# Value projections and heads' loads rearranged around the start of the attention loop of a decoder layer

## The chip, the cores and the metric

One core of a Trainium2 chip. The metric is device microseconds of one execution of the whole program.

## The reference

One decoder layer on x (4 batches, 1024 rows, 256 columns, fp32): self-attention with 16 heads of 16 columns, cross-attention to 64 context rows, and a mixture of small expert networks; after each, a residual and a layer norm. Only the first part matters here:

```python
qkv = jnp.einsum('bnc,cd->bnd', x, w_qkv).reshape(B, N, 3, NUM_HEADS, HEAD_DIM)
q, k, v = (qkv[:, :, 0], qkv[:, :, 1], qkv[:, :, 2])
q, k = _apply_rope(_rmsnorm(q, q_scale), _rmsnorm(k, k_scale))
attn = jax.nn.softmax(jnp.einsum('bqhd,bkhd->bhqk', q * HEAD_DIM ** -0.5, k), axis=-1)
out = jnp.einsum('bhqk,bkhd->bqhd', attn, v).reshape(B, N, C)
```

## The kernel before

The program runs in four phases, each a block in which every engine has its own instruction stream and semaphores order them. The first, `attention_phases`, computes the self-attention; the others (cross-attention, routing, combining) are not touched.

**Pairs.** The 4096 rows of x are cut into 16 *pairs* of two 128-row tiles, four pairs to a batch. For a pair p, TensorE multiplies x by w_qkv: 512 columns of Q and K (`project_qk`, L327) and 256 of V, each in two accumulating matmuls per tile u. The Q and K columns are copied to `raw` (ScalarE L570 in the prologue), V to `vall` (ScalarE L572, in the loop VectorE L722, `v_copy`). Then `squares` (ScalarE L578, in the loop GpSimd L921), VectorE's `product` with the cosine table (L660), GpSimd's two products with the sine table and its sum (L922, L924, L928), VectorE's `mean_square` (L665), the inverse root (L670 and L65 to L71, 12 small dependent operations) and `normalised` (L677). TensorE transposes the result (`turn_parts`, L339), and it is split in a high and a low fp16 part (`high_part` L585 on ScalarE in the prologue, L690 on VectorE in the loop; `low_part` L683 on VectorE).

**Stacks.** SP stores the parts in DRAM (`store_parts`, L228, four DMAs a pair, semaphore `parts_written`) and loads them back in another layout, the stacks `kst` and `qst` (`load_stacks`, L210, 16 DMAs a call), in which 64 partitions hold four combinations of parts of one head. A stack has 8 *pair heads* (two heads of opposite parity on 128 partitions) and 1024 columns for a batch. `high_part(p)` overwrites the parts and so waits until the stores of pair p − 1 have landed.

**Groups.** The loop goes over 16 groups i, four heads (two pair heads) of one batch each; groups 0 to 3 are batch 0. A group has 16 steps, each with two score tiles (`scores`, L394) and two exponentials on ScalarE (L601, 128x1024 each). After every odd step TensorE does the value products of two steps (`values`, L408, `vall` as weights); after every even step there is a slot for one other job (`between`). With p = i + 5, group i works on pair p in its slots: step 0 and 6 project Q and K, 2 and 4 transpose pair p − 1, 8 and 12 transpose the output (L415), step 10 projects V. That is so for groups 0 to 10; then all 16 pairs are projected.

**Prologue.** Pairs 0 to 4 are projected before the loop, Q, K and V together, and pairs 0 to 3 transposed and stored. TensorE's order is fixed by hand: project(p + 1), then the transposes of p. SP, too, has a hand-written queue, which it works through in order, and a wait in it holds up all that is behind: the stores of pairs 0 and 1, the stack loads of columns 0 to 511 for the first two pair heads (FIRST_HEADS, semaphore `early_stacks[0]`), the same columns for the other six (LATER_HEADS, `stacks_loaded[0]`), the stores of pairs 2 and 3, the loads of columns 512 to 1023 in the same two portions (`early_stacks[1]`), then x for pairs 8 to 12. Step 0 of the loop waits for `early_stacks[0]`, step 4 for `early_stacks[1]`, group 1 for `stacks_loaded[0]`. Slot 0 of group 0 waits for `parts_ready` 8, the low parts of pair 3. In the loop SP stores pair i + 4 and loads its stacks, loads x for a pair from 13 on in groups 0 to 2, and stores the attention output.

The flag that chooses `row_maxima` is computed from the scales; these branches are not taken here.

Of the kernel before, what the change touches and what calls it, by code (L numbers as in the profile page):

```python
# [13 lines left out]
P = 128  # L14
B, N, C = 4, 1024, 256
H, D = 16, 16
# [12 lines left out]
SPREAD = 2.0 ** SPREAD_BITS  # L29
WIDE = 18.0  # L30
AHEAD = 5
XSLOTS = 8
VSLOTS = 18
PAIRS = B * KT // 2
# [9 lines left out]
def wait(eng, sem, value):  # L44

    if not (isinstance(value, int) and value <= 0):
        eng.wait_ge(sem, value)
# [26 lines left out]
def attention_phases(nc, io, qk_parts, attn_scratch, shift_scratch, b2p, ones, ident, early):  # L74

    with ExitStack() as ctx:  # L76
# [103 lines left out]
        TILES = HG * KT  # L180
        PART_STORES = 16 * SPLIT * 2
        STACK_LOADS = 16 * 2 * len(Q_PART) * 2
        FIRST_HEADS, LATER_HEADS, ALL_HEADS = slice(0, HG // 2), slice(HG // 2, H // 2), slice(0, H // 2)

        def stacks_of(b):

# [27 lines left out]
        def _(sp):  # L214
# [66 lines left out]
            sp.dma_start(ident[:], io["ident"]).then_inc(ident_loaded, 16)  # L281
            load_x(5, 3, x_rest)

            for p in range(4):
                store_parts(p)
                if p % 2 == 1:
                    sp.wait_ge(parts_written, PART_STORES * (p + 1))
                    col = (p - 1) * 2 * P
                    load_stacks(sp, (1, 0), 0, col, 4 * P, FIRST_HEADS, early_stacks[p // 2])
                    load_stacks(sp, (1, 0), 0, col, 4 * P, LATER_HEADS, stacks_loaded[0])  # L290
            load_x(8, 5, x_late[0])
            sp.wait_ge(flag_ready, 1)
            general = sp.value_load(flag[:], min_val=0, max_val=1)
# [2 lines left out]
            for i in range(GROUPS):  # L296
                if i == PAIRS - AHEAD:
                    sp.wait_ge(qn_ready, PAIRS)
                    for dst, src in ((b2, io["b2"]), (b2_mask[:], io["b2_mask"]), (b2_ones[:], io["b2_ones"])):
                        sp.dma_start(dst, src).then_inc(bias_loaded, 16)  # L300
                if i == EARLY_GROUP:
                    load_early()
                if i > 0:
                    store_attn(2 * i - 1)
                p = i + AHEAD - 1
                if p < PAIRS:
                    store_parts(p)
                    sp.wait_ge(parts_written, PART_STORES * (p + 1))
                    b = p // 4
                    if b > 1:  # L310
                        sp.wait_ge(qk_done, (b - 1) * GPB * 2 * 2 * KT)
                    load_stacks(sp, (0, 1), b, (p % 4) * 2 * P, 2 * P, ALL_HEADS, stacks_loaded[b % 2])
                if i < 3:
                    sp.wait_ge(v_ps, 2 * (AHEAD + i) + 2)
                    load_x(13 + i, 1, x_late[1 + i])
                store_attn(2 * i)
                if i + 1 < GROUPS:
                    load_shift(i + 1)
# [6 lines left out]
        def _(pe):  # L325
# [13 lines left out]
                    mm = pe.transpose(bank[:, c * P:(c + 1) * P], qn[:, u, c * P:(c + 1) * P], ident[:])  # L339
                mm.then_inc(t_ps, 1)  # L340

            def project(p):
                wait_x(p)
                for u in range(2):
                    wait(pe, raw_ready, 2 * (p - 1) + u + 1)
                    for ci in range(2):
                        mm = project_qk(p, u, S[u][:, 0:512], ci, slice(0, 512))
                    mm.then_inc(qk_ps, 1)
                    wait(pe, v_ready, 2 * (p - 1) + u + 1)
                    for ci in range(2):  # L350
                        mm = project_qk(p, u, S[u][:, 512:512 + C], ci, slice(512, 512 + C))
                    mm.then_inc(v_ps, 1)

            pe.wait_ge(w_loaded, 16)
            project(0)
            pe.wait_ge(ident_loaded, 16)
            for p in range(4):
                project(p + 1)
                pe.wait_ge(qn_ready, p + 1)
                for u in range(2):  # L360
                    wait(pe, parts_ready, 2 * (p - 1) + u + 1)
                    turn_parts(p, u, (X, O)[u])

            pe.wait_ge(flag_ready, 1)
            general = pe.value_load(flag[:], min_val=0, max_val=1)
# [118 lines left out]
            def between(i, s):  # L484

                p = i + AHEAD
                new, old = p < PAIRS, p - 1 < PAIRS
                if (i, s) in EARLY_JOBS:
                    early_job(i, s)
                    return  # L490
                if new and s == 0:
                    wait_x(p)
                    pe.wait_ge(parts_ready, 8)
                    wait(pe, at_taken, 2 * i - 1)
                    for ci in range(2):
                        mm = project_qk(p, 0, X[:], ci, slice(0, 512))
                    mm.then_inc(qk_ps, 1)
                elif old and s == 2:
                    pe.wait_ge(qn_ready, p)
                    if new:  # L500
                        pe.wait_ge(raw_ready, 2 * p + 1)
                    else:
                        pe.wait_ge(at_taken, 2 * i - 1)
                    turn_parts(p - 1, 0, X)
                elif old and s == 4:
                    pe.wait_ge(parts_ready, 2 * p - 1)
                    turn_parts(p - 1, 1, X)
                elif new and s == 6:
                    pe.wait_ge(parts_ready, 2 * p)
                    for ci in range(2):  # L510
                        mm = project_qk(p, 1, X[:], ci, slice(0, 512))
                    mm.then_inc(qk_ps, 1)
                elif s == 8 and i > 0:
                    if new:
                        pe.wait_ge(raw_ready, 2 * p + 2)
                    elif old:
                        pe.wait_ge(parts_ready, 2 * p)
                    else:
                        pe.wait_ge(at_taken, 2 * i - 1)
                        pe.wait_ge(early_taken, EARLY_JOBS.index((i, 6)) + 1)  # L520
                    turn_output(2 * i - 1)
                elif new and s == 10:
                    pe.wait_ge(raw_ready, 2 * p + 2)
                    wait(pe, at_taken, 2 * i)
                    for u in range(2):
                        for ci in range(2):
                            mm = project_qk(p, u, X[:, u * C:(u + 1) * C], ci, slice(2 * C, 3 * C))
                    mm.then_inc(v_ps, 2)
                elif s == 12:
                    wait(pe, v_ready, 2 * min(p + 1, PAIRS))  # L530
                    wait(pe, at_taken, 2 * i)
                    if i >= EARLY_GROUP:
                        pe.wait_ge(early_taken, EARLY_JOBS.index((i, 10)) + 1)
                    turn_output(2 * i)

            STEPS = GROUPS * 2 * KT
            for n in range(STEPS + 2):
                i, s = n // (2 * KT), n % (2 * KT)
                if n < STEPS:
                    if n == 0:  # L540
                        pe.wait_ge(raw_ready, 2 * AHEAD)
                        pe.wait_ge(v_ready, 2 * AHEAD)
                    if s == 0:
                        if i == 0:
                            pe.wait_ge(early_stacks[0], STACK_LOADS)
                        elif i % GPB == 0 or i == 1:
                            pe.wait_ge(stacks_loaded[i // GPB % 2], stacks_of(i // GPB))
                        row_maxima(i)
                    elif n == KT // 2:
                        pe.wait_ge(early_stacks[1], STACK_LOADS)  # L550
                    scores(n, 0)
                    scores(n, 1)
                if n % 2 == 1 and n >= 3:
                    values(n - 3)
                    values(n - 2)
                elif n < STEPS:
                    between(i, s)
# [3 lines left out]

        @block.scalar
        def _(act):
            def evacuate(p):
                for u in range(2):
                    act.wait_ge(qk_ps, 2 * p + u + 1)
                    if p >= 2:
                        act.wait_ge(swapped, p - 1)
                    wait(act, products, p - 1)
                    nc.scalar.copy(raw[:, p % 2, u, :], S[u][:, 0:512]).then_inc(raw_ready, 1)  # L570
                    act.wait_ge(v_ps, 2 * p + u + 1)
                    nc.scalar.copy(vall[:, (2 * p + u) % VSLOTS, :, 0:D],  # L572
                                   S[u][:, 512:512 + C].rearrange("p (h d) -> p h d", d=D)).then_inc(v_ready, 1)

            def squares(p):
                act.wait_ge(raw_ready, 2 * p + 2)
# [9 lines left out]
                        .then_inc(hi_ready, 1)  # L586

            act.wait_ge(pads_set, 1)
            evacuate(0)
            squares(0)  # L590
            for p in range(4):
                evacuate(p + 1)
                squares(p + 1)
                high_part(p)
            for n in range(GROUPS * 2 * KT):
                for j in range(2):
                    tile = 2 * n + j
# [8 lines left out]
        def _(dve):  # L606
# [268 lines left out]
            for i in range(GROUPS):  # L875
# [18 lines left out]
                if new:  # L894
                    product(p)
                copy_output(2 * i)
                if new:
                    v_copy(p)
                    mean_square(p)
                divide_output(2 * i)  # L900
                if new:
# [1092 lines left out]
```

## Time and profile before

| | us |
|---|---|
| three timed runs | 999.84, 1003.98, 1007.32 |
| median | 1003.98 |
| the profiled execution | 1007.65 |
| its span, first to last instruction | 1005.9 |
| TensorE / ScalarE / VectorE busy | 871.3 / 739.6 / 540.3 |
| mean granted TensorE clock | 0.947 |

The prologue takes about the first 57 us of the span, the attention loop lasts until about 600 us, the three other phases take the rest. Times of rows are microseconds from the start of the span. Operands are named by the buffer they live in: `early` holds xT, raw, the normalised rows and the squares.

### The profile page before, as it was taken

The page shows a single profiled execution, that of the slowest core. Times are in us where ns is not written, and L with a number is a line of the kernel's source. Part 1 is how long each engine was busy: PE and PEld are TensorE (multiplying, and loading weights), DVE is VectorE, ACT ScalarE, POOL GpSimd, SP SyncE. Part 2 cuts the span into 40 slices and gives each one's busy share as a digit, 9 for nine tenths or more (in the row PEclk, how much of TensorE's full clock was granted, in tenths as well). Part 3 has the DMA queues.
Part 4 walks back from the last instruction along what each step waited for, and adds up shares of the span by engine and source line. Part 5 has one row for each costly group of instructions (what it writes and reads, how often), then busy time and mean ns, then how long its engine had stood idle before and what let it go on. Part 6 is the DMA issues. An engine that isn't in the chain of part 4 may idle for free. (4 is left out here: it accounts for less than half of the span.)

```text
span 1005.9 us, 19345 instructions
## 1 busy us (share of the span) xinstructions
PE 871.3 (87%) x7708; PEld 402.5 (40%) x7708; DVE 540.3 (54%) x1151; ACT 739.6 (74%) x1109; POOL 232.6 (23%) x122
## 2 busy tenths in 40 slices
PE   5758999999999999998999987999998576579883
PEld 2422233323332233222333325766665344365652
DVE  7952354435444444441243336888898465635676
ACT  2337999889999899998999975788888454533425
POOL 4423012211221022137100005445554100010000
PEclk9778999999999999998999997999999789789997
DMA  3277133112211221135400003111500030000004
GB/s 123 60 118 161 46 85 85 45 31 75 75 48 28 74 75 51 31 111 136 133 7 7 12 14 108 43 43 49 189 1 2 25 143 3 2 3 2 3 2 167
DMA packets 92312, 60.70 MB, mean 60 GB/s; under 512 B 41009, under 2 KB 87985, under 8 KB 91825
## 3 DMA queue, kind: packets, MB, share of 16 engines
q1 hardware_dynamic: 92208, 59.28, 21.2%
q8 instruction: 70, 1.15, 0.5%
q14 instruction: 34, 0.27, 0.1%
HBM read 42.48 MB, written 16.78 MB: 59 GB/s over the span
## 5 line engine op out<-in xcount | busy, mean ns | idle before, releaser
L601 ACT ACTIVATE prob<-S 128x1024 f32<-128x1024 f32 x512 | 480.4, 1028 | 51.0 <-PE S L394 50.9
L408 PE MATMUL O<-prob,vall 128*32 128x512 f32 x2048 | 249.0, 604 | 0.0
L394 PE MATMUL S<-qst,kst 64*128 64x512 f16 x1024 | 169.3, 387 | 18.2 <-ACT prob L601 10.4
L394 PEld LDWEIGHTS S<-qst,kst 64*128 64x128 f16 x1024 | 35.3, 94 | 193.9 <-ACT prob L601 171.6
L408 PEld LDWEIGHTS O<-prob,vall 128*32 128x32 f32 x2048 | 53.9, 110 | 118.1 <-issue 110.8
L921 POOL TENSOR_TENSOR early<-early 128x1024 f32<-128x1024 f32 x11 | 21.9, 1986 | 281.4 <-DVE early L714 281.4
L327 PE MATMUL X<-wqkv,early 128*128 128x256 f32 (+1 forms) x176 | 67.3, 516 | 10.4 <-DVE parts L683 10.4
L1417 POOL TENSOR_TENSOR pn<-pr,rden 128x1024 f32<-128x1024 f32 x32 | 60.7, 1902 | 38.5 <-DVE rden L1341 38.5
L714 DVE COPY early<-X 128x512 f32<-128x512 f32 x22 | 15.2, 691 | 78.5 <-PE X L327 78.5
L1410 POOL TENSOR_TENSOR x_all<-early 128x1024 f32<-128x1024 f32 x8 | 18.9, 2364 | 162.4 <-POOLq L76 118.7
L728 DVE COPY oT<-O 128x512 f32<-128x512 f32 x32 | 22.0, 688 | 57.1 <-PE O L408 57.1
L734 DVE RECIPROCAL rden<-X 128x16 f32<-128x16 f32 x32 | 8.2, 258 | 78.1 <-PE X L415 78.1
L1815 ACT COPY resT<-E 128x512 f32<-128x512 f32 x32 | 18.7, 586 | 40.6 <-PE E L1777 40.6
L327 PEld LDWEIGHTS X<-wqkv,early 128*128 128x128 f32 x176 | 31.2, 192 | 37.2 <-issue 35.5
L1317 DVE TENSOR_REDUCE mx<-SS 128x16 f32<-128x1024 f32 x32 | 38.9, 1217 | 12.5 <-PE SS L1137 12.5
L1777 PE MATMUL E<-ident,res 128*128 128x128 f32 x256 | 42.8, 293 | 3.1 <-ACT res L1810 3.1
L928 POOL TENSOR_TENSOR ra<-ra,rb 128x1024 f32<-128x1024 f32 x16 | 37.6, 2351 | 22.2 <-DVE ra L660 21.9
L1137 PE MATMUL SS<-early 64*128 64x256 f32 x256 | 38.2, 420 | 3.5 <-PEq L76 3.2
L1145 PE MATMUL W<-ident,pn 128*128 128x128 f32 x256 | 34.1, 284 | 7.6 <-DVE y L1344 4.0
L1238 ACT COPY pT<-W 128x1024 f32<-128x1024 f32 x32 | 31.6, 1014 | 11.2 <-PE W L1145 11.2
L327 PE MATMUL S<-wqkv,early 128*128 128x512 f32 (+1 forms) x80 | 33.1, 576 | 6.4 <-DMA wqkv<-in_w_qkv 6.1
L1228 ACT ACTIVATE pr<-SS,less_mx 128x64 f32<-128x64 f32 x128 | 37.9, 349 | 0.8 <-DVE less_mx L1324 0.8
(187 smaller groups left out, 1363.2 us busy)
## 6 DMA issues: line engine op xcount, KB each, us to landing
qk_parts<-parts SPq DMA_DIRECT2D x64, 128.0 KB, 2.0
qst<-qk_parts SPq DMA_DIRECT2D x96, 64.0 KB, 2.4
kst<-qk_parts SPq DMA_DIRECT2D x96, 64.0 KB, 2.4
attn_scratch<-attn SPq DMA_DIRECT2D x32, 128.0 KB, 2.1
w<-in_W SPq DMA_DIRECT2D x1, 4096.0 KB, 12.5
w<-in_W2T SPq DMA_DIRECT2D x1, 4096.0 KB, 12.8
out<-x_all SPq DMA_DIRECT2D x8, 512.0 KB, 2.9
at<-attn_scratch SPq DMA_DIRECT2D x24, 128.0 KB, 2.6
```

Of the source, the lines that this page charges most:

```text
L327: return pe.matmul(bank, x_tile(p, u, ci), wqkv[:, ci, cols], start=(ci == 0), stop=(ci == 1))
L394: mm = pe.matmul(S[tile % 3][:, parity * QW:(parity + 1) * QW], kst[rows, b % 2, pair, kt * P:(kt + 1) * P], qst[rows, b % 2, pair, qh * Q ...
L408: mm = pe.matmul(O[h * VW:(h + 1) * VW, :], vall[:, (b * KT + kt) % VSLOTS, g * HG + h, :], prob[:, n % PROBS, h, :], start=(kt == 0), sto ...
L601: nc.scalar.activation(prob[:, n % PROBS, 2 * j:2 * j + 2, :].rearrange("p h q -> p (h q)"), S[tile % 3][:], ACT.Exp, scale=1.0 / (D ** 0. ...
L928: nc.gpsimd.tensor_tensor(ra[:, p % 2], ra[:, p % 2], rb[:], ALU.add).then_inc(rotated, 1)
L1137: mm = pe.matmul(SS[t % 2][:, col:col + TILE_HEADS * KC], qT[rows, g, t * P:(t + 1) * P], kept["kbd"][rows, c // 2, g].rearrange("p h k -> ...
L1145: mm = pe.transpose(W[PROB_BANK[t]][:, h * P:(h + 1) * P], pn[:, t, h * P:(h + 1) * P], ident[:])
L1228: ins = nc.scalar.activation(pr[:, t, head], SS[t % 2][:, head], ACT.Exp, bias=less_mx[:, j:j + 1], scale=float(D) ** -0.5, accum_out=tota ...
L1238: nc.scalar.copy(pT[:, :, t * P:(t + 1) * P], W[PROB_BANK[t]][:].rearrange("p (h q) -> p h q", q=P)) \
L1317: nc.vector.tensor_reduce(mx[:, t % 2, :], SS[t % 2][:].rearrange("p (h k) -> p h k", k=KC), AX.X, ALU.max).then_inc(max_ready, 1)
L1417: nc.gpsimd.tensor_tensor(pn[:, t, :].rearrange("p (h k) -> p h k", k=KC), pr[:, t, :].rearrange("p (h k) -> p h k", k=KC), rden[:, t, :, ...
L1777: mm = pe.transpose(turn_banks[k % 2][:, g * HALF_C:(g + 1) * HALF_C], res[:, 4 * k + g, :], ident[:])
```

## The change

V of the first eight pairs is projected in the prologue (V_AHEAD = 8), and Q and K of the first five, as before. `project` is split in `project_both` (Q and K of one tile) and `project_v`; V of pairs 4, 5 and 6 goes between project(3) and the transposes of pair 2, V of pair 7 between pair 4's Q and K and the transposes of pair 3. Groups 0, 1 and 2 have no V job in slot 10 and no v_copy. FIRST_HEADS grows from two pair heads to four (groups 0 and 1), LATER_HEADS shrinks from six to four; the later heads of both column halves are loaded after the first heads of both. Group 2 instead of group 1 waits for them.

```diff
+V_AHEAD = 8
...
-        FIRST_HEADS, LATER_HEADS, ALL_HEADS = slice(0, HG // 2), slice(HG // 2, H // 2), slice(0, H // 2)
+        FIRST_HEADS, LATER_HEADS, ALL_HEADS = slice(0, H // 4), slice(H // 4, H // 2), slice(0, H // 2)
...
-            for p in range(4):
-                store_parts(p)
-                if p % 2 == 1:
-                    sp.wait_ge(parts_written, PART_STORES * (p + 1))
-                    col = (p - 1) * 2 * P
-                    load_stacks(sp, (1, 0), 0, col, 4 * P, FIRST_HEADS, early_stacks[p // 2])
-                    load_stacks(sp, (1, 0), 0, col, 4 * P, LATER_HEADS, stacks_loaded[0])
+            store_parts(0)
+            store_parts(1)
+            sp.wait_ge(parts_written, PART_STORES * 2)
+            load_stacks(sp, (1, 0), 0, 0, 4 * P, FIRST_HEADS, early_stacks[0])
+            store_parts(2)
+            store_parts(3)
+            sp.wait_ge(parts_written, PART_STORES * 4)
+            load_stacks(sp, (1, 0), 0, 4 * P, 4 * P, FIRST_HEADS, early_stacks[1])
+            for half in range(2):
+                load_stacks(sp, (1, 0), 0, half * 4 * P, 4 * P, LATER_HEADS, stacks_loaded[0])
...
-                    sp.wait_ge(v_ps, 2 * (AHEAD + i) + 2)
+                    sp.wait_ge(qk_ps, 2 * (AHEAD + i) + 2)
...
+            pe.wait_ge(w_loaded, 16)
+            for p in range(4):
+                for u in range(2):
+                    project_both(p, u)
+                    project_v(p, u)
+                if p == 0:
+                    pe.wait_ge(ident_loaded, 16)
+                elif p < 3:
+                    turn_both(p - 1)
+            for p in range(4, 7):
+                for u in range(2):
+                    project_v(p, u)
+            turn_both(2)
+            for u in range(2):
+                project_both(4, u)
+            for u in range(2):
+                project_v(7, u)
+            turn_both(3)
...
-                elif new and s == 10:
+                elif new and s == 10 and p >= V_AHEAD:
...
+                    if new:
+                        pe.wait_ge(raw_ready, 2 * p + 2)
...
-                        pe.wait_ge(v_ready, 2 * AHEAD)
+                        pe.wait_ge(v_ready, 2 * V_AHEAD)
...
-                        elif i % GPB == 0 or i == 1:
+                        elif i % GPB == 0 or i == GPB // 2:
...
-            evacuate(0)
-            squares(0)
             for p in range(4):
-                evacuate(p + 1)
-                squares(p + 1)
-                high_part(p)
+                for u in range(2):
+                    raw_out(p, u)
+                    v_out(p, u)
+                squares(p)
+                if 0 < p < 3:
+                    high_part(p - 1)
+            for p in range(4, 7):
+                for u in range(2):
+                    v_out(p, u)
+            high_part(2)
+            for u in range(2):
+                raw_out(4, u)
+            squares(4)
+            for u in range(2):
+                v_out(7, u)
+            high_part(3)
...
+                if new and p >= V_AHEAD:
+                    v_copy(p)
                 if new:
-                    v_copy(p)
                     mean_square(p)
```

TensorE in the prologue before, from the Q and K products of pair 3 to the transposes of pair 3 (x512 is Q and K, x256 is V, `ident` a transpose):

```order
L327 MATMUL S0<-wqkv,early 128x512 x2
L327 MATMUL S0<-wqkv,early 128x256 x2
L327 MATMUL S1<-wqkv,early 128x512 x2
L327 MATMUL S1<-wqkv,early 128x256 x2
L339 MATMUL X<-ident,early 128x128 x4
L339 MATMUL O<-ident,early 128x128 x4
L327 MATMUL S0<-wqkv,early 128x512 x2
L327 MATMUL S0<-wqkv,early 128x256 x2
L327 MATMUL S1<-wqkv,early 128x512 x2
L327 MATMUL S1<-wqkv,early 128x256 x2
L339 MATMUL X<-ident,early 128x128 x4
L339 MATMUL O<-ident,early 128x128 x4
```

And now, from the V products of pair 3's second tile on:

```order
L331 MATMUL S1<-wqkv,early 128x256 x2
L331 MATMUL S0<-wqkv,early 128x256 x2
L331 MATMUL S1<-wqkv,early 128x256 x2
L331 MATMUL S0<-wqkv,early 128x256 x2
L331 MATMUL S1<-wqkv,early 128x256 x2
L331 MATMUL S0<-wqkv,early 128x256 x2
L331 MATMUL S1<-wqkv,early 128x256 x2
L343 MATMUL X<-ident,early 128x128 x4
L343 MATMUL O<-ident,early 128x128 x4
L331 MATMUL S0<-wqkv,early 128x512 x2
L331 MATMUL S1<-wqkv,early 128x512 x2
L331 MATMUL S0<-wqkv,early 128x256 x2
```

Twelve V matmuls (pairs 4, 5, 6) now stand ahead of the transposes of pair 2, and pair 4's V is no longer between its Q and K products; V of pair 7 follows them.

SP's queue before, from the stores of pairs 0 and 1 to the load of x for pairs 8 to 12 (the second number of a stack load is its pair heads):

```order
L228 DMA qk_parts<-parts 128x2x256 x8
L210 DMA kst<-qk_parts 16x2x512 x8
L210 DMA qst<-qk_parts 16x2x512 x8
L210 DMA kst<-qk_parts 16x6x512 x8
L210 DMA qst<-qk_parts 16x6x512 x8
L228 DMA qk_parts<-parts 128x2x256 x8
L210 DMA kst<-qk_parts 16x2x512 x8
L210 DMA qst<-qk_parts 16x2x512 x8
L210 DMA kst<-qk_parts 16x6x512 x8
L210 DMA qst<-qk_parts 16x6x512 x8
L217 DMA early<-in_xT 128x2x1280
```

And now:

```order
L229 DMA qk_parts<-parts 128x2x256 x8
L211 DMA kst<-qk_parts 16x4x512 x8
L211 DMA qst<-qk_parts 16x4x512 x8
L229 DMA qk_parts<-parts 128x2x256 x8
L211 DMA kst<-qk_parts 16x4x512 x8
L211 DMA qst<-qk_parts 16x4x512 x8
L211 DMA kst<-qk_parts 16x4x512 x8
L211 DMA qst<-qk_parts 16x4x512 x8
L211 DMA kst<-qk_parts 16x4x512 x8
L211 DMA qst<-qk_parts 16x4x512 x8
L218 DMA early<-in_xT 128x2x1280
```

The stores of pairs 2 and 3 stand behind 16 loads instead of 32; the count of loads is the same, and the later heads of both halves come last.

## Rows read from the trace of the kernel before

**Rows 1.** The page's first line.

```profile
span 1005.9 us, 19345 instructions
```

**Rows 2.** Windows: stretch, length, busy time of each engine, PEclk, DMA share, GB/s.

```profile
47.00:51.00 4.00, 3.62 (x11) 2.59 (x12) 3.96 (x6) 1.17 (x2) 2.35 (x1) 0.50 0.23 58
58.00:66.00 8.00, 0.00 (x0) 0.00 (x0) 0.71 (x1) 0.25 (x1) 3.77 (x3) 0.79 1.02 148
...
107.00:140.00 33.00, 32.45 (x232) 10.03 (x227) 14.56 (x29) 30.09 (x33) 6.70 (x4) 1.00 0.23 64
...
600.00:800.00 200.00, 173.76 (x1028) 122.15 (x1028) 161.68 (x364) 146.56 (x400) 93.32 (x46) 0.96 0.18 55
800.00:1006.00 206.00, 144.90 (x3008) 99.63 (x3008) 122.72 (x231) 92.86 (x164) 3.60 (x1) 0.87 0.11 43
```

**Rows 3.** Timeline, 47 to 82 us: start, us, engine, operation, idle before it.

```profile
47.24 1.22 DVE L660 TENSOR_TENSOR ra<-early,rope_c 128x1024 f32<-128x1024 f32 x1
47.38 1.12 PE L339 MATMUL X<-ident,early 128*128 128x128 f32 x4 [6.16 <-DVE early L677]
...
50.23 0.68 DVE L683 TENSOR_TENSOR parts<-O,parts 128x512 f16<-128x512 f32 x1
...
54.07 1.23 DVE L677 TENSOR_TENSOR early<-ra,rstd 128x1024 f32<-128x1024 f32 x1
...
65.75 0.58 ACT L585 CAST parts<-X 128x512 f16<-128x512 f32 x1 [8.30 <-DMA qk_parts<-parts]
...
67.87 3.75 PE L327 MATMUL X<-wqkv,early 128*128 128x512 f32 x4 [10.37 <-DVE parts L683]
...
81.05 1.03 PE L394 MATMUL S<-qst,kst 64*128 64x512 f16 x4 [3.69 <-DMA qst<-qk_parts]
```

**Rows 4.** Timeline of SP's queue, 50 to 92 us.

```profile
50.81 3.73 SPq L210 DMA_DIRECT2D kst<-qk_parts  x8
...
58.35 11.34 SPq L228 DMA_DIRECT2D qk_parts<-parts  x8
71.18 3.59 SPq L210 DMA_DIRECT2D kst<-qk_parts  x8
74.81 4.78 SPq L210 DMA_DIRECT2D qst<-qk_parts  x8
...
89.89 1.93 SPq L228 DMA_DIRECT2D qk_parts<-parts  x4
```

**Rows 5.** Timeline of VectorE and GpSimd, 41 to 51 us.

```profile
41.12 1.31 POOL L922 TENSOR_TENSOR rb<-early,rope_s 128x512 f32<-128x512 f32 x1
41.24 1.28 DVE L66 TENSOR_TENSOR nh<-ms,minus_half 128x64 f32<-128x64 f32 x1
...
42.56 1.18 DVE L67 TENSOR_TENSOR rstd<-magic,rstd 128x64 int32<-128x64 int32 x1
...
51.22 0.22 DVE L66 TENSOR_TENSOR nh<-ms,minus_half 128x64 f32<-128x64 f32 x1
```

**Rows 6.** Timeline of TensorE and ScalarE in groups 0 and 1.

```profile
104.17 0.96 PE L394 MATMUL S<-qst,kst 64*128 64x512 f16 x6
...
107.86 0.61 PE L394 MATMUL S<-qst,kst 64*128 64x512 f16 x4
...
128.61 0.61 PE L394 MATMUL S<-qst,kst 64*128 64x512 f16 x4
129.14 1.99 PE L327 MATMUL X<-wqkv,early 128*128 128x256 f32 x8
...
133.46 0.60 PE L394 MATMUL S<-qst,kst 64*128 64x512 f16 x4
```

**Rows 7.** DMA issues by size: KB each, median us to landing.

```profile
qst<-qk_parts SPq DMA_DIRECT2D x96, 64.0 KB, 2.4
...
qst<-qk_parts SPq DMA_DIRECT2D x16, 96.0 KB, 5.3
...
kst<-qk_parts SPq DMA_DIRECT2D x16, 32.0 KB, 1.8
```

More of the change, by code:

```diff
@@ L340, in turn_parts, with project_both, project_v, turn_both @@
                 mm.then_inc(t_ps, 1)
-            def project(p):
+            def project_both(p, u):
                 wait_x(p)
[L344 to L358, printed above, removed]
+                wait(pe, raw_ready, 2 * (p - 1) + u + 1)
+                for ci in range(2):
+                    mm = project_qk(p, u, S[u][:, 0:512], ci, slice(0, 512))
+                mm.then_inc(qk_ps, 1)
+            def project_v(p, u):
+                wait_x(p)
+                wait(pe, v_ready, 2 * (p - 1) + u + 1)
+                for ci in range(2):
+                    mm = project_qk(p, u, S[u][:, 512:512 + C], ci, slice(512, 512 + C))
+                mm.then_inc(v_ps, 1)
+            def turn_both(p):
                 pe.wait_ge(qn_ready, p + 1)
@@ L563, in _, with raw_out, v_out @@
         def _(act):
[L564 to L573, printed above, removed]
+            def raw_out(p, u):
+                act.wait_ge(qk_ps, 2 * p + u + 1)
+                if p >= 2:
+                    act.wait_ge(swapped, p - 1)
+                wait(act, products, p - 1)
+                nc.scalar.copy(raw[:, p % 2, u, :], S[u][:, 0:512]).then_inc(raw_ready, 1)
+            def v_out(p, u):
+                act.wait_ge(v_ps, 2 * p + u + 1)
+                nc.scalar.copy(vall[:, (2 * p + u) % VSLOTS, :, 0:D],
+                               S[u][:, 512:512 + C].rearrange("p (h d) -> p h d", d=D)).then_inc(v_ready, 1)
             def squares(p):
```

## The prediction

> **What bounds the kernel now.** I read the page's head first: a span of 1005.9 us [rows 1]; the profiled execution took 1007.65 us, 1.75 us more, while the three timed runs gave 999.84, 1003.98 and 1007.32 us. So the profile stands 3.67 us above their median. I work in the span and take the difference off the median.
>
> Then the windows by stage [rows 2]. From 107 us on, a group of four heads lasts 33 us, TensorE is busy for 32.45 us of it at a granted clock of 1.00 and ScalarE for 30.09 us: the loop is full. Ahead of it there are holes. TensorE does nothing from 58 to 66 us, and nothing from 41.2 to 47.4 (47.38 − 6.16) [rows 3]. A microsecond won there, or a job taken out of the loop, moves everything behind it.
>
> Then the timeline of the prologue, for what ends each hole [rows 3]. Four waits matter. (a) The transposes of pair 2 wait 6.16 us for VectorE's normalised rows, until 47.38. The granted clock is then 0.50, the lower level of 1.2 GHz, and project(4) behind them is slow. (b) ScalarE's high_part(3) waits 8.30 us for a DMA, until 65.75: for the stores of pair 2. (c) The first projection of the loop waits 10.37 us for what follows from (b), VectorE's low_part(3), until 67.87. (d) The fifth score step waits 3.69 us for the loads of stack columns 512 to 1023, until 81.05.
>
> Then SP's queue, for why (b) is late [rows 4]. Pair 2's parts are ready at 50.91 (50.23 + 0.68) [rows 3]. By then SP has just issued the 16 loads for the first two pair heads; from 50.81 it issues 16 more for the other six. Only at 58.35 does it reach the stores of pair 2, which land behind the 16 loads of 96 KB, 1.5 MB [rows 7], and ScalarE goes on at 65.75. (c) and (d) are this lateness handed on: low_part(3) ends just ahead of 67.87, the next loads start at 71.18, 3.31 us later (the stores of pair 3 and their landing), and scores(4) at 81.05, 9.87 us after that.
>
> **The loads.** The change puts the stores of pairs 2 and 3 ahead of the loads of the later heads. The same 16 loads are issued first, so SP is free at 50.8 and stores pair 2 at 50.9 instead of 58.35, with 1 MB of loads ahead of it instead of 2 MB. Four stores take about 2 us to issue and land some 2 us later: by 55 or 56. So high_part(3) no longer waits for a DMA but for the transposes of pair 3, and these for VectorE.
>
> VectorE is what is late next. Before, normalised(3) ran from 54.07 to 55.30 [rows 3]. Here lies the term I had to choose. Project(4) before ended late because TensorE had gone to 1.2 GHz. Now V products of pairs 4 to 6 fill hole (a): a pair's V takes 1.99 us in the loop [rows 6], three take 5.97 us, and the hole is 6.16 us. TensorE stays at 2.4 GHz, the transposes take 1.1 us for both tiles instead of 1.12 for one, the Q and K products of pair 4 (twice V's columns) about 3.8 us more, and raw(4) is copied by 52.9. Before, it came only after project(4) at half the clock, some three microseconds later. GpSimd starts its two rotated products then, while VectorE is in the chain of small operations of the inverse root. Rows 5 show what that does: beside GpSimd's product at 41.12 and the one right behind it, two such operations took 1.28 and 1.18 us, where one takes 0.22 us undisturbed. Cost 1.06 + 0.96 = 2.0 us. Bounds: nothing if the two don't meet (as in the root around 51.22), 2.0 us if both hit. GpSimd's waiting for raw(4) is all that kept them apart, so I take 2.0.
>
> The Trainium skill, SBUF — State Buffer, section "SBUF: two separate sides", says that the port pair that VectorE shares with GpSimd is a lock held for a whole instruction, for VectorE operations with two SBUF inputs among others. By that rule the sum has the 2.0 us; by bandwidth sharing it would have less. The rows agree with the lock: an operation of 0.22 us ends when GpSimd's 1.31 us one does.
>
> So normalised(3) ends at 55.3 + 2.0 = 57.3. Product, mean square and the two low parts took 50.91 − 47.24 = 3.67 us a round earlier [rows 3]; transposes and high parts lie beside the first two. Low_part(3) ends at 61.0, TensorE goes on at 61.1 instead of 67.87. With the same 3.31 us for stores and landing the loads start at 64.4 instead of 71.18.
>
> These first loads now carry four pair heads, 64 KB instead of 32 KB. Rows 7: loads of 32 KB land 1.8 us after issue, those of 64 KB later in the kernel 2.4 us, those of 96 KB up to 5.3 us. 16 of 64 KB are 1.05 MB, 7.1 us at the 148 GB/s of the window 58 to 66 [rows 2], less than the 8.4 us that SP needs to issue 16 (74.81 + 4.78 − 71.18) [rows 4]. I take +0.6 us from the rows of 64 KB, with bounds 0 and +3.5. So scores(4) start at 64.4 + 9.87 + 0.6 = 74.9 instead of 81.05: **6.2 us won**.
>
> The Trainium skill, DMA: Bandwidth & Descriptors, section "Bandwidth", calls transfers under 64 KB descriptor-dominated, so that 32 KB and 64 KB should cost nearly the same; by it the term is near 0 and the gain 6.8 us. The landings of 32, 64 and 96 KB rise with size, so the trace here agrees only in part.
>
> **What hides the rest.** The remaining 32 loads now follow, and SP has issued all 48 by about 89.6 (64.4 + 48 × 0.525), then the x of pairs 8 to 12 (1.31 MB); pair 4's stores go out at about 91.5 instead of 89.89 [rows 4]. At 148 GB/s x and the stores, 1.8 MB, land by about 102. VectorE needs them when it takes pair 5's parts, step 2 of group 1: before at about 112.7 (107.86 + 4.85 [rows 6]), after at about 106. Cover 4 us, and what is late beyond it would count in full. The later heads are for group 2, which starts 33 us after 107.86: over 25 us of cover. The load of x for pair 13 and store_attn stand behind pair 4's loads in SP's queue and are wanted no earlier than the end of group 1. Cost nothing. V(7) lies between project(4) and the transposes of pair 3, in time in which VectorE is late: nothing.
>
> **The loop.** Groups 0, 1 and 2 lose their V job at step 10 and VectorE's v_copy. TensorE rows [rows 6]: a pair of steps with the V job goes from 128.61 to 133.46, 4.85 us; one with an empty slot from 104.17 to 107.86, 3.69 us, and there TensorE waits for ScalarE. Difference 1.16 us, three times: **3.5 us won**. Lower bound 0.97 us each: ScalarE idles 33.0 − 30.09 = 2.9 us in a group [rows 2], which has three jobs of that size. VectorE's copy was not waited for: 0.
>
> Sum: 6.2 + 3.5 = 9.7 us. Span 996.2, the profiled execution's time 998.0, and from the median 1003.98 − 9.7 = **994.3 us**.
>
> **Rivals.**
> 1. VectorE and GpSimd don't meet. The gain is 11.7 us: 992.3. For it: the root around 51.22 ran free [rows 5]. Against it: GpSimd was waiting for raw(4) then, which is now early.
> 2. The wider first loads land like those of 96 KB. Then +3.5 instead of +0.6, gain 6.8: 997.2. For it: the 5.3 us of rows 7. Against it: those ran in a queue already full.
> 3. The V products overrun hole (a). If they run at 1.2 GHz they take 11.9 us instead of 5.97, 5.8 us too long; 2.4 us of that are hidden behind product and mean square. The chain gains 2.8 instead of 6.2; sum 6.3: 997.7. For it: they only just fit. Against it: they follow the products of pair 3 without a pause, and low clock shows here only behind pauses (0.50 in 47 to 51, 0.79 in 58 to 66). The Trainium skill, TensorE: Matmul & The Clock Gate, Part 1, says that the clock falls when the engine idles and activity brings it back; by that rule there is no overrun, and the 0.50 behind the 6.16 us pause agrees.
> 4. Slower: the stages after the loop start at another moment and get less clock. In 800 to 1006 us TensorE is busy 144.9 us at 0.87, in 600 to 800 173.8 us at 0.96 [rows 2]; together about 0.915. At a mean of 0.888 the 9.7 us are gone (318.7 × (0.915/0.888 − 1)), at 0.86 20.4 us are lost and the time is 1014.7. For it: three runs of one kernel lie 7.5 us apart. Against it: nothing in those stages is changed, and the clock follows their own gaps.
>
> **How the numbers follow.** Forecast 0.55, rival 1 0.13, rival 2 0.20, rival 3 0.06, rival 4 0.06. The likeliest is 994.3. The bounds of the three terms give 991.7 to 997.8; the runs' own spread of about 3 us on either side widens that to 989 to 1001, which leaves out rival 4 and little else. The line of faster by over 1% (about what a measurement of this kernel can tell from no change) is 993.9, just under the forecast. Of the forecast's chance somewhat under half falls beyond it, of rival 1 nearly all, of the others almost nothing: 0.40 faster, 0.55 within 1%, 0.05 slower.
>
> **What the profile after would show.** Right: high_part(3) at about 58 us with no DMA as releaser; TensorE busy from 41 to about 47 and a clock near 1.00 at 47 to 51; small operations of 1.2 us in the root of pair 3; low_part(3) ending near 61; scores(4) at about 75, still waiting for qst; groups 1 and 2 31.8 us long, group 3 33.0. Wrong: high_part(3) still waiting for qk_parts; normalised(3) at 54.07 (rival 1); a landing over 3 us for the 64 KB loads (rival 2); transposes of pair 2 later than 47.4 (rival 3); or a shorter loop start given back after 600 us (rival 4).

## The result, and the profile after

| | us | ratio to before, 95% interval |
|---|---|---|
| before, 15 runs | 1004.95 | |
| after, 15 runs | 993.37 | 0.9894 [0.9867, 0.9921] |
| after, timed again beside e1, e5 and e6, 12 runs | 995.71 (before there 1003.38) | 0.9925 [0.9903, 0.9947] |

The change makes the kernel faster, by 0.75 to 1.06%. The page of the kernel after:

```profile
span 991.6 us, 19371 instructions
PE 866.7 (87%) x7708; PEld 399.9 (40%) x7708; DVE 539.8 (54%) x1148; ACT 740.9 (75%) x1115; POOL 231.8 (23%) x122
```

The two profiled spans differ by 14.3 us, more than the timed runs do: each is one execution. So I go along the span and ask at each mark how far ahead the kernel is.

The windows of after, columns as in [rows 2]: the pause of pair 2, the stretch of [rows 2] at 47 to 51, the former hole, the stretches on both sides of the wait for the stacks, and then three stretches that each run from slot 12 of one group to slot 12 of the next: groups 0 to 1, 1 to 2 and 2 to 3. The V job of slot 10 falls into each of them once, and only the last still has it.

```profile
42.00:47.00 5.00, 4.59 (x21) 3.38 (x19) 4.62 (x12) 2.62 (x7) 1.62 (x2) 1.00 0.36 103
47.00:51.00 4.00, 3.65 (x15) 2.22 (x16) 3.97 (x6) 1.70 (x4) 2.35 (x1) 1.00 0.37 109
...
58.00:66.00 8.00, 7.26 (x20) 2.39 (x18) 7.38 (x19) 3.83 (x5) 2.35 (x1) 0.50 0.28 81
66.00:75.00 9.00, 4.18 (x32) 1.26 (x30) 1.38 (x2) 4.85 (x6) 0.00 (x0) 0.88 0.45 127
75.00:81.00 6.00, 6.00 (x33) 1.68 (x30) 1.38 (x2) 4.11 (x5) 0.00 (x0) 0.61 0.50 141
...
93.34:125.15 31.81, 30.71 (x218) 8.66 (x217) 13.86 (x28) 29.88 (x33) 6.72 (x4) 1.00 0.33 90
125.15:156.97 31.82, 30.72 (x218) 8.66 (x217) 13.87 (x28) 29.89 (x33) 6.71 (x4) 1.00 0.25 67
156.97:189.97 33.00, 32.45 (x226) 10.03 (x225) 14.56 (x29) 30.09 (x33) 6.69 (x4) 1.00 0.26 70
```

The V products fill the pause, and TensorE is at 2.4 GHz at 47 to 51, where it was at 1.2. The stretch 58 to 66 is no longer empty. But the clock is at half there, and it is low again behind the wait, at a mean of 0.61 from 75 to 81.

The timeline of after from 47 to 76 us, beside [rows 3]:

```profile
47.35 0.66 PE L343 MATMUL X<-ident,early 128*128 128x128 f32 x4 [0.71 <-DVE early L712]
...
52.58 1.27 POOL L958 TENSOR_TENSOR rb<-early,rope_s 128x512 f32<-128x512 f32 x1 [1.66 <-ACT early L592]
52.73 1.19 DVE L71 TENSOR_TENSOR nt<-nt,nh 128x64 f32<-128x64 f32 x1
53.80 1.25 POOL L960 TENSOR_TENSOR rb<-early,rope_s 128x512 f32<-128x512 f32 x1
53.96 1.17 DVE L72 SCALAR_TENSOR_TENSOR rstd<-nt,rstd 128x64 f32<-128x64 f32 x1
55.17 0.22 DVE L70 TENSOR_TENSOR nt<-rstd 128x64 f32<-128x64 f32 x1
...
55.95 1.23 DVE L712 TENSOR_TENSOR early<-ra,rstd 128x1024 f32<-128x1024 f32 x1
...
57.23 1.12 PE L343 MATMUL X<-ident,early 128*128 128x128 f32 x4 [3.62 <-DVE early L712]
...
58.38 0.59 ACT L609 CAST parts<-X 128x512 f16<-128x512 f32 x1 [4.26 <-PE X L343]
...
60.08 0.68 DVE L718 TENSOR_TENSOR parts<-O,parts 128x512 f16<-128x512 f32 x1
...
60.91 3.75 PE L331 MATMUL X<-wqkv,early 128*128 128x512 f32 x4 [0.74 <-DVE parts L718]
...
74.42 1.03 PE L415 MATMUL S<-qst,kst 64*128 64x512 f16 x4 [4.03 <-DMA qst<-qk_parts]
```

High_part(3) is at 58.38 instead of 65.75 and its releaser is TensorE, no longer a DMA. GpSimd's two products for pair 4 stand in the root of pair 3, and beside each one VectorE operation of 0.22 us takes 1.2 us. The score step comes at 74.42 instead of 81.05 and still waits for qst, now 4.03 us.

SP's queue of after, beside [rows 4]:

```profile
50.91 11.83 SPq L229 DMA_DIRECT2D qk_parts<-parts  x8
64.22 3.60 SPq L211 DMA_DIRECT2D kst<-qk_parts  x8
67.86 4.67 SPq L211 DMA_DIRECT2D qst<-qk_parts  x8
...
87.96 0.56 SPq L218 DMA_DIRECT2D early<-in_xT  x1
89.86 2.03 SPq L229 DMA_DIRECT2D qk_parts<-parts  x4
```

### The profile page after: what moved, and what is told of

The parts are those of the page before. It is cut to its first block and busy times, and to the rows that moved or that the text cites. A ratio compares the mean times of both kernels' runs of the same rounds, so it can differ in the third digit from the quotient of the medians.

```text
span 991.6 us, 19371 instructions
## 1 busy us (share of the span) xinstructions
PE 866.7 (87%) x7708; PEld 399.9 (40%) x7708; DVE 539.8 (54%) x1148; ACT 740.9 (75%) x1115; POOL 231.8 (23%) x122
## 5 line engine op out<-in xcount | busy, mean ns | idle before, releaser
L331 PE MATMUL X<-wqkv,early 128*128 128x512 f32 (+1 forms) x152 | 61.4, 536 | 0.7 <-DVE parts L718 0.7
L964 POOL TENSOR_TENSOR ra<-ra,rb 128x1024 f32<-128x1024 f32 x16 | 37.7, 2354 | 25.5 <-DVE ra L695 25.3
L331 PE MATMUL S<-wqkv,early 128*128 128x256 f32 (+1 forms) x104 | 36.9, 514 | 6.5 <-DMA wqkv<-in_w_qkv 6.0
L725 DVE CAST parts<-X 128x512 f16<-128x512 f32 x24 | 16.6, 692 | 38.7 <-PE X L343 38.7
```

The costliest lines, as they stand in the source:

```text
L331: return pe.matmul(bank, x_tile(p, u, ci), wqkv[:, ci, cols], start=(ci == 0), stop=(ci == 1))
L964: nc.gpsimd.tensor_tensor(ra[:, p % 2], ra[:, p % 2], rb[:], ALU.add).then_inc(rotated, 1)
```

## How far ahead, mark by mark

I read marks off ScalarE's timeline: when the first exponential of a step or group starts, and when the last one ends. Where a row merges several exponentials, they follow each other at even distances. The first loads of x shift a whole trace by up to 1.8 us, so every trace is moved until normalised(2) starts at 46.10, as in the kernel before. All in us; the kernels of the experiments stand in the same table.

```text
kernel                 step 4  group 1  group 4  group 12  group 13  loop end
before                  81.70   108.27   208.30    471.89    504.96    598.15
before, again           81.17   107.94   208.25    471.79    504.85    598.04
after                   75.11   100.37   198.02    461.54    491.95    585.13
after, again            74.93    99.67   197.32    461.40    492.90    586.09
after, timed            75.03   100.16   198.17    461.43    491.84    585.03
e1 loads only           73.83    98.26   198.39    461.66    493.15    586.34
e1 again                74.03    98.46   198.78    461.75    492.26    585.46
e2 V only               81.55   107.03   204.50    468.43    501.50    594.68
e3 pool waits pair 4    73.56    97.77   195.21    459.45    489.87    583.05
e5 narrow first         74.50   102.28   201.52    465.04    495.45    588.66
e6 keys first           70.78    94.06   191.04    454.41    484.82    578.02
e6 again                70.78    94.06   191.89    455.61    486.03    579.22
e7 keys and pool        72.36    95.63   193.15    456.87    488.93    582.12
e8 loads, keys, no V    72.90    97.34   197.59    460.77    492.71    585.91
```

After is 6.6 us ahead at step 4, 7.9 at group 1 and 10.3 at group 4 and still at group 12. Group 12 adds 2.7 us. What lies behind the loop takes 405 to 413 us over all profiles, 407.7 and 411.2 in the two of before, 406.5 to 409.6 in the three of after; nothing under 3 us is read from it.

## The experiments

Theory: SP's order wins the time on the chain, the lock between GpSimd and VectorE (while one works, the other's operation takes longer) takes 2 us of it back, the V jobs win 3.5 us, each by itself. Rivals: filling the pause is what shortens the chain; or something other than the lock paces low_part(3).

**One part alone.** e1 has SP's order and the wider first loads alone, and leaves the V jobs where before had them. e2 has the V products alone. The edit of e2 against after; that of e1 against before is the same with the signs turned round:

```diff
-        FIRST_HEADS, LATER_HEADS, ALL_HEADS = slice(0, H // 4), slice(H // 4, H // 2), slice(0, H // 2)
+        FIRST_HEADS, LATER_HEADS, ALL_HEADS = slice(0, HG // 2), slice(HG // 2, H // 2), slice(0, H // 2)
...
-            store_parts(0)
-            store_parts(1)
-            sp.wait_ge(parts_written, PART_STORES * 2)
-            load_stacks(sp, (1, 0), 0, 0, 4 * P, FIRST_HEADS, early_stacks[0])
-            store_parts(2)
-            store_parts(3)
-            sp.wait_ge(parts_written, PART_STORES * 4)
-            load_stacks(sp, (1, 0), 0, 4 * P, 4 * P, FIRST_HEADS, early_stacks[1])
-            for half in range(2):
-                load_stacks(sp, (1, 0), 0, half * 4 * P, 4 * P, LATER_HEADS, stacks_loaded[0])
+            for p in range(4):
+                store_parts(p)
+                if p % 2 == 1:
+                    sp.wait_ge(parts_written, PART_STORES * (p + 1))
+                    col = (p - 1) * 2 * P
+                    load_stacks(sp, (1, 0), 0, col, 4 * P, FIRST_HEADS, early_stacks[p // 2])
+                    load_stacks(sp, (1, 0), 0, col, 4 * P, LATER_HEADS, stacks_loaded[0])
...
-                        elif i % GPB == 0 or i == GPB // 2:
+                        elif i % GPB == 0 or i == 1:
```

> SP's new order and the four-head first loads alone; the projections as in the kernel before. Theory (two separate terms, and a port lock that the V products bring on): TensorE goes to half clock in its pause at 41 to 47 us, raw(4) comes at about 56 us, GpSimd's products miss the root of pair 3, normalised(3) starts at 54.1, low_part(3) ends at about 59.5, scores(4) start at about 73 us, a little earlier than the 74.42 of the full change. The V jobs stay: groups 1 and 2 last 33.0 us. Gain over the kernel before about 7.9 us, ratio 0.992. Rival (the filled pause is what shortens the chain): scores(4) later than 75 us and a gain of 5 us or less.

> The V products moved alone; SP's order and the two-head first loads as before. Theory: high_part(3) still waits until about 65.7 us for the stores of pair 2, scores(4) start at about 81.0 us as before; groups 0 to 2 lose 1.16 us each: gain 3.5 us, ratio 0.9965. The lock in the root of pair 3 is there (two operations of 1.2 us) and costs nothing, since the stores are later. Rival (the V products also help the chain, or cost it): scores(4) off 81.0 by 2 us or more.

e2 did what was said: 0.9959 [0.9934, 0.9984]; step 4 stays at 81.55, 3.8 us ahead at group 4. The wait for the stores is still there, and the lock costs nothing beside it:

```profile
66.05 0.59 ACT L606 CAST parts<-X 128x512 f16<-128x512 f32 x1 [11.43 <-DMA qk_parts<-parts]
```

e1 was right at step 4 (7.9 us ahead) and wrong behind it: 0.9888 [0.9861, 0.9914] instead of 0.992, as fast as the full change. From step 4 to group 1 it needs 24.4 us, the kernel before 26.6, with the same work. Windows of before, at 0.61 behind its wait at step 4, and of e1:

```profile
81.00:88.00 7.00, 6.95 (x33) 1.98 (x34) 1.38 (x2) 4.35 (x5) 0.00 (x0) 0.61 1.06 149
```

```profile
57.00:65.00 8.00, 3.10 (x12) 0.99 (x12) 7.55 (x17) 5.76 (x7) 3.74 (x3) 0.99 0.34 94
65.00:72.00 7.00, 5.63 (x24) 1.44 (x24) 2.23 (x4) 2.17 (x3) 0.00 (x0) 0.52 0.46 126
72.00:80.00 8.00, 7.47 (x48) 2.33 (x52) 2.57 (x4) 6.52 (x7) 0.46 (x1) 1.00 0.48 140
```

```profile
66.01 1.09 PE L342 MATMUL X<-ident,early 128*128 128x128 f32 x4 [3.08 <-DVE early L717]
...
72.53 0.61 PE L397 MATMUL S<-qst,kst 64*128 64x512 f16 x4 [0.89 <-DMA qst<-qk_parts]
```

Here TensorE's long pause (3.08 us) comes earlier, the low clock (0.52) falls into 65 to 72 us where the loads are waited for anyway, the wait at step 4 is 0.89 us, and the clock is full behind it. In after it is 0.61 over 75 to 81.

That was the cue for a new theory: the full change pays the lock and 2 us of half clock behind the wait at step 4, together about what its V jobs win. A second timing of both, unchanged, on one chip:

> The full change, unchanged, timed on the same chip as the next two. Theory: first exponentials at 75.0 (step 4) and 100 (group 1), ratio 0.989; group 12 takes 30.4, 31.5 or 33.1 us by chance.

> The loads' new order alone, a second time, beside the full change on one chip. Theory (the V products add only about 0.5 us to the loads' gain, since lock and clock take back 3): within 2 us of the full change. Rival (the equality of 0.9888 and 0.9894 was chance, and the V products are worth their 3.5 us): 3 us or more slower than the full change.

After 0.9925 [0.9903, 0.9947], e1 0.9911 [0.9881, 0.9940]: e1 is 2.4 us faster by the medians, a little more than the 2 us expected as the most, and the intervals overlap. So on top of the loads the V products win nothing that can be measured; at group 4 the traces of after are 0.2 to 1.5 us ahead of those of e1.

**The lock.** e3 is after, and GpSimd waits for normalised(3) ahead of pair 4:

```diff
                 wait(pool, rotated, p)
+                if p == 4:
+                    pool.wait_ge(qn_ready, p)
```

> The full change, and GpSimd waits for normalised(3) before its products for pair 4. Theory (the lock costs 2 us on the chain): the root of pair 3 has no operation over 0.3 us, normalised(3) starts at 54.1 instead of 55.95, low_part(3) ends at about 58.9, scores(4) start at about 72.5: 1.9 us faster than the full change, ratio to the kernel before about 0.987. Rival (something else paces low_part(3), the transposes or ScalarE): low_part(3) still ends at 60.8 and the time is that of the full change.

The time is 0.9849 [0.9818, 0.9879], clear of the second timing of after and just overlapping the first. The root of pair 3 has no long operation, and low_part(3) ends at 58.88 instead of 60.79, 1.9 us earlier (both moved as in the table). Against the mean of the three profiles of after, 1.5 us of this are left at step 4; group 1 comes 2.3 us earlier, and the other 0.8 lie in the stretch behind step 4, where the low clock is shorter in e3 (0.75 over the first 6 us behind the wait, where after has 0.61). GpSimd's first product for pair 4 now runs behind normalised(3), beside VectorE's own product for pair 4, and there it is GpSimd that is held. So the two long operations were what the early V products cost on the chain.

```profile
56.51 2.08 POOL L960 TENSOR_TENSOR rb<-early,rope_s 128x512 f32<-128x512 f32 x1 [4.51 <-DVE early L712]
```

**The wait at step 4.** e6 is after with one more semaphore: the keys of columns 512 to 1023 are needed at step 4, the queries only at step 8. The row maxima of group 0 wait for both.

```diff
+        early_keys = sem("early_keys")
...
-            load_stacks(sp, (1, 0), 0, 4 * P, 4 * P, FIRST_HEADS, early_stacks[1])
+            load_stacks(sp, (1,), 0, 4 * P, 4 * P, FIRST_HEADS, early_keys)
+            load_stacks(sp, (0,), 0, 4 * P, 4 * P, FIRST_HEADS, early_stacks[1])
...
                     if i == 0:
-                        pe.wait_ge(early_stacks[1], STACK_LOADS)
+                        pe.wait_ge(early_keys, STACK_LOADS // 2)
+                        pe.wait_ge(early_stacks[1], STACK_LOADS // 2)
...
                     elif n == KT // 2:
-                        pe.wait_ge(early_stacks[1], STACK_LOADS)
+                        pe.wait_ge(early_keys, STACK_LOADS // 2)
+                    elif n == KT:
+                        pe.wait_ge(early_stacks[1], STACK_LOADS // 2)
```

> The full change, and step 4 waits for the 8 key loads alone, step 8 for the 8 query loads, each with a semaphore of its own. Theory (the wait of 4.03 us at step 4 is for loads that only step 8 needs, and the low clock behind it is its consequence): keys land at about 70.2 us, scores(4) start at about 70.5 instead of 74.42, TensorE stays at full clock, and group 1 starts 5 us earlier than in the full change; ratio about 0.984. Rival (the wait comes back at step 8, or elsewhere): step 8 waits until 74.4 or later and the gain over the full change is under 2 us.

> The full change with the keys awaited apart from the queries, a second time, beside the full change on one chip. Theory: first exponentials at 70.8 (step 4) and 94.1 (group 1), no low clock between 72 and 90 us, 6 to 7 us below the full change. Rival (the gain of the first timing was chance beyond the 4 us of the wait itself): 4 us or less.

0.9827 [0.9799, 0.9855] and 0.9835 [0.9806, 0.9863]: the fastest kernel of the study, 986.37 us beside 995.71 of after on the same chip. That is 9.3 us by the medians, more than the 6 to 7 expected and than the 6 us that the traces show at group 1. ScalarE's timeline of e6, and one window of TensorE:

```profile
64.34 11.14 ACT L641 ACTIVATE prob<-S 128x1024 f32<-128x1024 f32 x12 [4.37 <-PE S L418]
76.00 1.94 ACT L641 ACTIVATE prob<-S 128x1024 f32<-128x1024 f32 x2 [0.52 <-PE S L418]
```

```profile
72.00:80.00 8.00, 7.31 (x52) 1.92 (x48) 1.99 (x3) 7.03 (x8) 3.56 (x2) 1.00 0.48 139
```

Twelve exponentials run through steps 1 to 6 without a gap, where after had 4.23 and 1.75 us between them:

```profile
75.08 3.94 ACT L636 ACTIVATE prob<-S 128x1024 f32<-128x1024 f32 x4 [4.23 <-PE S L415]
80.77 1.94 ACT L636 ACTIVATE prob<-S 128x1024 f32<-128x1024 f32 x2 [1.75 <-PE S L415]
```

Against the mean of after, e6 is 4.2 us ahead at step 4 and 6.0 us at group 1: the first is the wait, and the other 1.8 go with the clock behind it, 1.00 at 72 to 80. From step 4 to group 1 e6 needs 23.3 us, e3 24.2 and after 24.7 to 25.3, all with the same work: this is the price of the low clock there.

**Both, and the keys without V.** e7 is after with the edits of e3 and of e6; e8 is e1 with the edit of e6.

> The full change with both edits, keys awaited apart from queries, and GpSimd's products for pair 4 after normalised(3). Theory (with the wait at step 4 gone, the chain up to low_part(3) sets the start of the loop): low_part(3) ends at about 58.9 instead of 60.8, and this 1.5 to 2 us comes on top of the keys' gain: first exponential of group 1 at about 92.3 instead of 94.06, ratio about 0.981. Rival (TensorE's own work in group 0 then sets the pace, or a wait at step 8 comes up): the time of the kernel with the keys alone, 0.983.

> SP's new order and the keys awaited apart, V products as in the kernel before. Loads alone gave 0.9888, as much as the full change, 0.9894. Theory (the V products win 3.5 us in the loop and lose as much in the prologue, 1.3 us by the lock and 2 us by the clock behind the wait at step 4, which the keys remove): here only the 0.9 us wait at step 4 goes, the time is 1 to 1.5 us below loads alone, ratio about 0.987, and the full change with the keys, 0.9827, stays 4 us faster; so without the wait the V products are worth their place. Rival (the V products are worth nothing in either): the same time as the full change with the keys, 0.983.

e7 did not do what was expected, and did not stay level with e6 either: 0.9884 [0.9842, 0.9925], 1.6 us behind e6 at step 4 and at group 1, where it should have been 1.8 ahead. GpSimd, VectorE and TensorE of e7:

```profile
57.82 2.38 POOL L971 TENSOR_TENSOR ra<-ra,rb 128x1024 f32<-128x1024 f32 x1
```

```profile
58.03 2.25 DVE L66 TENSOR_TENSOR rstd<-ms,one 128x64 int32<-128x64 int32 x1
```

```profile
65.14 1.09 PE L345 MATMUL X<-ident,early 128*128 128x128 f32 x4 [3.33 <-DVE early L754]
```

TensorE's window at the same place, first of e7, then of e6:

```profile
65.00:72.00 7.00, 6.87 (x32) 1.99 (x32) 1.38 (x2) 2.60 (x3) 0.00 (x0) 0.54 0.45 117
```

```profile
65.00:72.00 7.00, 6.05 (x46) 2.14 (x50) 2.69 (x4) 7.00 (x9) 0.00 (x0) 1.00 0.48 125
```

Low_part(3) ends 1.9 us earlier than in e6, but the late products push GpSimd's sum for pair 4 into the root of pair 4, where one VectorE operation takes 2.25 us instead of 0.22. So normalised(4) starts at 64.07, no earlier than in e6 (63.94, both moved as in the table), and with it the raw copy behind it. TensorE, which began 1.9 us earlier, waits 3.33 us for that copy at step 2 and goes on at a low clock (0.54), where e6 is at 1.00. In e3 this lies beside the wait at step 4; in e7 there is no such wait to hide it. The traces of e1 and e8, whose raw(4) is late too, show the same pause (3.08 us). The lock did not go away, it moved.

In e8 the trace moved as expected, 0.9 us ahead of e1 at step 4 and group 1. The time did not follow: 0.9937 [0.9917, 0.9957] instead of 0.987, 3 to 4 us above e1 for a trace that ends the loop level with it. The profiled execution, 993.04 us, was the fastest of its twelve (median 997.49), so this trace can't show the difference, and it stays open. The comparison that it was for holds: with the keys apart, V in the prologue (e6) is 5.7 to 6.6 us ahead of e8 at group 4, and the intervals of the times are apart.

**The width of the first loads.** e5 is after with FIRST_HEADS of two pair heads and group 1 waiting for the rest.

```diff
-        FIRST_HEADS, LATER_HEADS, ALL_HEADS = slice(0, H // 4), slice(H // 4, H // 2), slice(0, H // 2)
+        FIRST_HEADS, LATER_HEADS, ALL_HEADS = slice(0, HG // 2), slice(HG // 2, H // 2), slice(0, H // 2)
...
-                        elif i % GPB == 0 or i == GPB // 2:
+                        elif i % GPB == 0 or i == 1:
```

> The full change, but the first loads again carry two pair heads (32 KB) and the later ones six (96 KB), still issued last; group 1 waits for them. Theory (the width of the first loads costs 0.3 us at step 4, since SP's issuing sets their pace): scores(4) start at about 74.1 instead of 74.42. The later loads, 3.1 MB, start at 72.4 and at some 140 GB/s land at about 96, before group 1 at 100: no wait there either, the same time as the full change. Rival (the wide loads pay, or cost, microseconds): scores(4) at 72.5 or earlier; or group 1 has to wait and the time is 2 us or more above the full change.

Step 4 comes about 0.5 us earlier than in the three profiles of after, so the width cost half a microsecond. The expectation that group 1 would not wait was wrong. TensorE stops ahead of group 1, where this kernel waits for the later loads (the row names no releaser), and goes on at a lower clock; pair 4's stack loads start at 103.73 instead of 95.79.

```profile
101.23 0.61 PE L415 MATMUL S<-qst,kst 64*128 64x512 f16 x4 [2.24 <-issue]
101.76 2.89 PE L331 MATMUL X<-wqkv,early 128*128 128x512 f32 x4
```

It is 3.7 us behind the mean of after at group 4. The timed ratio, 0.9922 [0.9892, 0.9952], doesn't show a loss against the 0.9925 of after; the profiled execution was the slowest of its six (1002.85 us, median 995.04). So whether the wide first loads pay in time is not shown.

**Group 12.** Before needs 33.07 us for it, after 30.41, in code that neither differs in. The two kernels were profiled again, unchanged.

> The kernel before once more, unchanged. In its profile ScalarE needs 33.07 us from the first exponential of group 12 to that of group 13, in the full change 30.41; TensorE's clock falls there to 0.6 to 0.7 in the one and stays at 1.00 in the other. Theory (chance of the clock behind a 2 us wait for a load, no part of the change): this profile may show either length, 30.4 or 33.1 us. Rival (the change moves the loads so that the clock holds): 33.1 us again, and the full change again 30.4.

> The full change once more, unchanged. Theory (chance of the clock): group 12 takes 30.4 or 33.1 us, whichever it happens to be; up to group 12 the times repeat within 0.5 us: first exponential of step 4 at 75.1, of group 1 at 100.4. Rival (the change itself holds the clock): 30.4 us again.

Windows of before, then of after, again:

```profile
470.00:475.00 5.00, 2.85 (x16) 0.71 (x20) 0.00 (x0) 3.11 (x4) 0.70 (x1) 0.72 0.87 200
475.00:480.00 5.00, 5.00 (x28) 1.32 (x24) 1.38 (x2) 2.93 (x4) 0.00 (x0) 0.59 0.89 298
```

```profile
460.00:465.00 5.00, 4.57 (x28) 0.85 (x24) 0.34 (x1) 3.83 (x5) 0.00 (x0) 0.66 0.72 169
465.00:470.00 5.00, 5.00 (x38) 1.75 (x36) 1.61 (x3) 5.00 (x6) 0.33 (x1) 1.00 0.93 319
```

TensorE waits 1.6 to 2.3 us for the stack loads of pair 15 there in every kernel, and what follows depends on the clock behind it: one kernel gave 30.4, 31.5 and 30.4 us. That much is chance. But 33.07 us came in all three profiles with SP's old order (before twice, e2) and in none of the eleven with the new one, which took 30.4 to 32.1. Whether the change has a hand in it stays open; no kernel here removes that wait.

## Why the prediction was right, and where it wasn't

- **The chain.** 6.2 us forecast, 6.63 measured (81.05 to 74.42). High_part(3) without a DMA: 58.38, forecast about 58. Loads start at 64.22, forecast 64.4.
- **The lock.** Forecast 2.0 us; normalised(3) starts at 55.95 instead of 54.07, 1.9 us. Rival 1 didn't come. In e1, without the early V products, normalised(3) is back at 54.07 (moved as in the table), and e3, with them and without the two long operations, ends low_part(3) 1.9 us earlier. The Trainium skill's page SBUF — State Buffer, section "SBUF: two separate sides", says that either side can be the one blocked: in e3 GpSimd's product beside VectorE's took 2.08 us instead of 1.27, so the trace agrees.
- **The wider loads.** +0.6 forecast; 74.42 − 64.22 = 10.20 us instead of 9.87, +0.3, and 0.5 by e5. The 64 KB loads land in 2.3 us. Rival 2 didn't come. SP is through its 48 loads at 87.96, forecast 89.6, and pair 4's stores go out at 89.86, forecast 91.5: on this side there was more cover than forecast.
- **The V products.** They fit the pause (last transposes wait 0.71 us). Rival 3 didn't come.
- **The loop.** 31.82 instead of 32.98 us for groups 1 and 2 by ScalarE's marks: 1.16 us each, as forecast.
- **What the sum left out.** Up to group 12 after is 10.3 us ahead, forecast 9.7. The 2.7 us of group 12 were no term. The forecast of 994.3 us stands beside 993.37, and its gain of 0.97% between the two timings' 0.75 and 1.06%. Rival 4 didn't come. That the total lies within 1 us of the forecast is in part luck: the second timing's gain, 7.7 us, is 2 us below it.
- **The step that was wrong** doesn't show in the total: it has the V jobs as "3.5 us won" beside a lock of 2.0 us, so that V left where it was would lose 1.5 us. The runs put it near 0, since there is a third term, 1.5 to 2 us of low clock behind the wait at step 4 (24.7 to 25.3 us to group 1, 23.3 in e6), which e1 escapes and after doesn't. The prediction took that stretch as unchanged; in after it is, 25.3 + 1.2 us for the V job against 26.6, but not in e1.

## What to carry to other kernels

Work that filled a pause of TensorE made what follows faster here, and so made two other engines collide that were apart: look at who was waiting for the slow part. A wait was worth its length and the low clock behind it; where one semaphore covered operands that are needed at different steps, splitting it won 6 us here, nearly as much as the chain's reordering. And test parts of a change against each other, since two parts that each win alone need not add.

## What was not expected of the hardware

- Whether TensorE's clock falls behind a pause, and for how much of the stretch behind it, did not follow from that pause alone. With pauses of 3.6 and 4.0 us (after) it is at half in 58 to 66 and 0.61 in 75 to 81, with 3.08 and 0.89 us (e1) it is full behind the second; but in e3 it is 0.75 behind a wait of only 2.38 us, and at group 12 waits of 1.6 to 2.3 us left it full in some profiles and not in others. The Trainium skill, TensorE: Matmul & The Clock Gate, Part 1, names the moment of the change as varying from run to run. The traces agree: behind the same pause of 3.6 us the transposes of pair 3 took 1.12 us in one profile of after and 0.66 us in the other two.
- In e7 2.0 us of VectorE were lost at a place where nothing waited, and came back as a pause of TensorE of 3.33 us with a low clock behind it; step 4 came 1.6 us later than in e6.
